# Layer 1's indirect row transfers paced by the expert blocks, and the second batch's gathers moved from layer 2 into layer 3

### What is the reference?

```python
def _L1_ffn_ref(hidden_states, norm_weight, router_w, sw1, sb1, sw2, sb2, ew1, eb1, ew2, eb2):
    ...
    probs = jax.nn.sigmoid(flat @ router_w.T)
    scores, idx = jax.lax.top_k(probs, TOPK)
    w = scores / (jnp.sum(scores, axis=-1, keepdims=True) + 1e-06)
    ...
    h = jnp.maximum(jnp.einsum('td,edh->teh', flat, ew1) + eb1[None, :, :], 0.0)
    eo = jnp.einsum('teh,eho->teo', h, ew2) + eb2[None, :, :]
    routed = jnp.einsum('teo,te->to', eo, comb)
    return shared + routed.reshape(b, s, -1)

def reference(...):
    ...
    xn = _layernorm(x, axis=-1)
    s = _L1_attn_ref(xn, ...)          # state-space recurrence
    g = _silu(_L1_ffn_ref(xn, ...))    # mixture of experts
    x = x + s * g
    ...                                # layers 2 and 3 in the same form
```

### What does the change do?

The second batch's scatter no longer goes out in one piece: chunk c goes out in block k = 12 + c, its first transfer after the first products of block k and its second after the second products of block k - 2. The first batch's gathers are issued in the same way in blocks 26 to 33, after the streams' steps of that block. The steps of T0 and N0 are placed some blocks later, those of T1 some units later in layer 3. The second batch's gathers leave the recurrence and are issued behind products of layer 3 of batch 0. The wait for the stored rows of batch 1 comes before the recurrence.

```diff
 BESIDE = {...
-          24: ("G0", "G0"), 25: ("G0", "G0"), 26: ("M1.1", "G0", "G0"), 27: ("M1.1", "G0", "G0"),
-          28: ("M1.0",), 29: ("M1.1",), 30: ("C1",), 31: ("T0",), 32: ("T0",), 33: ("M1.1", "T0"), 34: ("T0",),
-          35: ("T0",), 36: ("M1.0", "S1.0", "N0"), 37: ("S1.1", "N0"), 38: ("M1.1",), 39: ("S1.1", "N0"), 40: ("M1.0",),
-          41: ("S1.1", "N0"), 42: ("M1.1", "N0")}
+          26: ("M1.1",), 27: ("M1.1",),
+          28: ("M1.0",), 29: ("M1.1",), 30: ("C1",), 31: ("T0",), 33: ("M1.1",), 34: ("T0",),
+          35: ("T0",), 36: ("M1.0", "S1.0", "T0"), 37: ("S1.1", "T0"), 38: ("M1.1", "N0"), 39: ("S1.1", "N0"),
+          40: ("M1.0", "N0"), 41: ("S1.1",), 42: ("M1.1", "N0"), 43: ("N0",)}
+SCATTER, GATHER = range(12, 20), range(26, 34)
-LATER = {3: "T1", 4: "T1", 5: "T1", 6: "T1", 7: "T1"}
+LATER = {5: "T1", 7: "T1", 8: "T1", 9: "T1", 10: "T1"}
...
+                def paced(k, part):
+                    pool.wait_ge(*(at_of(0, "eo_k", k - 2) if part else at_of(0, "hb", k, 1)))
...
                     for name in BESIDE.get(k, ()):
                         advance(name)
+                    if k in SCATTER:
+                        c = k - SCATTER[0]
+                        if c == 0:
+                            pool.wait_ge(*at_of(1, "dest"))
+                        pool.wait_ge(*at_of(1, "tok", c // C, "read"))
+                        for part in range(2):
+                            paced(k, part)
+                            row_out(1, c, part)
+                    if k in GATHER:
+                        c = k - GATHER[0]
+                        if c == 0:
+                            for i in range(2):
+                                pool.wait_ge(rows_out_sem[i], 16 * NSB // 2)
+                        for part in range(2):
+                            paced(k, part)
+                            row_back(0, c, part)
                 pool.wait_ge(ready["two"], 32)
                 pool.wait_ge(*at_of(0, "eo_k", B * NBLK - 1))
+                for i in range(2):
+                    pool.wait_ge(rows_out_sem[i], 16 * NSB)
...
-                            if b == 0:
-                                advance("G1")
...
+                    if b == 0:
+                        pool.wait_ge(*at_of(0, "acc", 1))
+                        for c in range(2 * C):
+                            for k in range(2):
+                                step_i, part = divmod(2 * c + k, 3)
+                                unit = step_i - 1 if step_i else EP3
+                                if part < 2:
+                                    pool.wait_ge(*at_of(0, ("gate3", "up3")[part], 0, unit))
+                                else:
+                                    pool.wait_ge(*at_of(0, ("s3", "pt3")[step_i % 2], step_i // 2, 0))
+                                row_back(1, c, k)
```

More of the change, by code:

```diff
@@ L2437, in _, with row_out, row_back @@
                     nc.gpsimd.memset(tile, value).then_inc(*once.step(name))
+                def paced(k, part):
+                    pool.wait_ge(*(at_of(0, "eo_k", k - 2) if part else at_of(0, "hb", k, 1)))
+                def row_out(n, c, k):
+                    pool.indirect_dma_start(slots_in[n], bass.IndirectOffsetOnAxis(dest[:, n, k, c:c + 1], 0),
+                                            tok[:, c], None).then_inc(scattered[n], 16)
+                def row_back(n, c, k):
+                    pool.indirect_dma_start(fetched[:, c, k], None, slots_out[n],
+                                            bass.IndirectOffsetOnAxis(dest[:, n, k, c:c + 1], 0)).then_inc(
+                                                fetched_sem[c // C], 16)
                 def front():
@@ L2442, in front @@
                         yield
+                    if n:
+                        return
                     pool.wait_ge(ready["blank"], 16 * B)
@@ L2447, in front @@
                         for k in range(2):
-                            pool.indirect_dma_start(slots_in[n], bass.IndirectOffsetOnAxis(dest[:, n, k, c:c + 1], 0),
-                                                    tok[:, c], None).then_inc(scattered[n], 16)
+                            row_out(n, c, k)
                 def nothing(*g):
@@ L2461, in mamba @@
                         nc.gpsimd.tensor_tensor(xi[:, j, t], xi[:, j, t], sr[:, j, t], ALU.mult).then_inc(*step("z", g))
[L2463 to L2476, removed]
+                advance = streams(dict(F=front, S=nothing, C=nothing, M=mamba, T=nothing, N=nothing), now)
                 def store_rows(q):
```

### What did one profiled run look like?

One profiled execution on the slowest core, in us unless ns is written; L12 is line 12 of the kernel. 1 busy time (PEld: TensorE's weight loads), 2 busy tenths in 40 slices (PEclk: granted clock), 3 DMA queues, 4 the chain that ended last, 5 costly groups with the idle time before them and its releaser, 6 DMA issues. The chain is left out here.

```text
span 719.2 us, 12248 instructions
## 1 busy us (share of the span) xinstructions
PE 649.8 (90%) x4114; PEld 413.8 (58%) x4114; DVE 434.5 (60%) x940; ACT 365.2 (51%) x845; POOL 197.5 (27%) x194
## 2 busy tenths in 40 slices
PE   6999899999997998989987998898988998899896
PEld 2776443798767566656655544454656665544353
DVE  1835665475339346845767587756766575666654
ACT  4411584646574443576477343452567468353331
POOL 2000066027273004745557100000147136300000
PEclk9956899999999999979999999999999999999999
DMA  8900021255554211100000000000000000000000
GB/s 306 352 2 0 0 88 59 89 161 174 173 149 146 83 46 31 27 0 2 21 11 1 1 1 0 15 0 1 17 0 3 1 1 1 1 1 0 16 1 15
DMA packets 24044, 35.95 MB, mean 50 GB/s; under 512 B 2792, under 2 KB 14800, under 8 KB 23472
## 3 DMA queue, kind: packets, MB, share of 16 engines
q1 hardware_dynamic: 21008, 27.95, 11.9%
q0 software_dynamic: 2976, 7.21, 3.5%
HBM read 25.98 MB, written 9.18 MB: 49 GB/s over the span
## 5 line engine op out<-in xcount | busy, mean ns | idle before, releaser
L1157 ACT ACTIVATE arena<-bank 128x512 f32<-128x512 f32 (+8 forms) x224 | 125.6, 565 | 135.3 <-PE bank L544 62.3
L544 PE MATMUL bank<-arena,w 128*64 128x128 f32 (+2 forms) x528 | 147.2, 427 | 7.5 <-ACT arena L1157 6.6
L1157 ACT ACTIVATE arena<-bank,arena 128x128 f32<-128x128 f32 (+1 forms) x244 | 87.8, 386 | 95.3 <-PE bank L544 49.6
L544 PE MATMUL bank<-arena 64*128 64x256 f32 (+8 forms) x832 | 119.3, 346 | 2.3 <-ACT arena L1157 2.1
L544 PEld LDWEIGHTS bank<-arena 64*128 64x128 f32 (+4 forms) x832 | 79.9, 182 | 31.7 <-issue 14.5
L544 PE MATMUL bank<-xn_b,w 128*128 128x512 f32 (+1 forms) x192 | 93.0, 608 | 4.8 <-DVE arena L2358 3.5
L544 PEld LDWEIGHTS bank<-arena,w 128*128 128x128 f32 (+1 forms) x528 | 61.9, 165 | 44.6 <-issue 28.0
L544 PE MATMUL bank<-arena,work 128*128 128x128 f32 x624 | 81.9, 278 | 4.9 <-DVE arena L2096 2.7
L544 PEld LDWEIGHTS bank<-arena,work 128*128 128x128 f32 x624 | 75.6, 192 | 15.7 <-issue 14.2
L2448 POOL DMA_INDIRECT slots_in<-arena x32 | 33.8, 1056 | 98.8 <-ACT arena L1157 90.5
L2518 POOL TENSOR_TENSOR arena<-arena,g2s 128x512 f32<-128x512 f32 x16 | 16.9, 1058 | 156.1 <-ACT work L1157 110.9
(11 more groups left out here) (223 smaller groups left out, 895.5 us busy)
## 6 DMA issues: line engine op xcount, KB each, us to landing
work<-in_ew SPq DMA_DIRECT2D x46, 256.0 KB, 3.1
slots_in<-work SPq DMA_DIRECT2D x2, 1472.0 KB, 18.6
arena<-slots_in SPq DMA_DIRECT2D x10, 256.0 KB, 3.9
slots_out<-arena POOLq DMA_DIRECT2D x10, 256.0 KB, 2.8
w_ew<-in_ew SPq DMA_DIRECT2D x1, 2048.0 KB, 12.8
w<-in_p SPq DMA_DIRECT2D x1, 1840.5 KB, 10.0
w<-in_p SPq DMA_DIRECT2D x1, 1297.0 KB, 10.6
w<-in_p SPq DMA_DIRECT2D x1, 1092.0 KB
```

The costliest lines, as they stand in the source:

```text
L544: return nc.tensor.matmul(o, lhsT, rhs, start=start, stop=stop, skip_group_check=True)
L1157: return nc.scalar.activation(o, i, f, bias=bias, scale=scale, **kw)
```

### How long did it take before?

| | |
|---|---|
| median of three runs (lowest, highest) | 717.11 us (712.77, 724.51) |
| the profiled execution: its time, its span | 720.97 us, 719.2 us |
| mean granted TensorE clock | 0.963 |
| busy: TensorE, VectorE, ScalarE, GpSimd | 649.8, 434.5, 365.2, 197.5 us |
| scatter of batch 1, from first to last start | 158.01 to 177.48 us |
| gathers of batch 0 | 199.05 to 218.63 us |
| gathers of batch 1, between the `mix` products | 284.45 to 363.09 us |
| transfers to and from `slots_out`, issue to landing | 2.7 / 2.8 / 4.3 us (min / median / max) |
| TensorE busy in 158 to 180, 180 to 199, 199 to 220 and 220 to 236 us | 22.00, 18.98, 19.75 and 13.21 us |

### Faster or slower?

Slower: a run takes 1.7% more time than it did.

The changed kernel takes 731.36 us (median of 10 runs, 721.42 to 741.39) against 718.92 us (10 runs, 711.13 to 731.77): ratio 1.0173, 95% interval 1.0107 to 1.0239, some 12.4 us slower. I had forecast 719.7 us and a range of 711 to 727 us. On this one core the mean granted clock differs from run to run (0.939 to 0.971 in the runs of the changed kernel) and the time with it; the ratios leave the disturbed runs out, and single parts of the change are therefore judged by stretches of the traces between the same instructions.

A forecast was written before the change was run, and what follows sets the result against it. Where the change acts, TensorE was taken to bound the kernel. The terms summed as 717.1 + 3 - 0.9 + 0.5 = 719.7 us, 8 times in 10 between 711 and 727 us.

The forecast's parts named there:

- The scatter keeps its place, no wait hangs on it: 0 us: Layer 1, blocks 12 to 19: batch 1's scatter stays at 158 to 178 us and costs 0 us.
- The gathers: Layer 1, T0 in block 34: batch 0's gathers land late, TensorE loses 4.5 us, the old 2.8 us go; +3 us.
- Layer 2: Recurrence of both halves: the gathers between the products cost little, and that goes; -0.9 us.
- Layer 3: End of the unit loop: T1 ends later, among VectorE's routing steps; perhaps +0.5 us.

The follow-up runs named there:

- the move into layer 3 alone: The kernel before with only the second batch's gathers moved into layer 3, T1 later, and the stored-rows wait ahead of the recurrence; ratio 1.0068.
- layer 1's part alone: The changed kernel with the second batch's gathers back between layer 2's products, T1 in its old units, no stored-rows wait before the clearing; ratio 1.0056.

### Why was the prediction wrong?

The main cause: in the expert blocks of layer 1, which TensorE works through almost without a gap, the paced transfers arrive later than the steps that need them, and TensorE waits twice, 3.8 us for the first rows of batch 1 and 5.4 instead of 2.8 us for the gathered rows of batch 0. Behind each wait it works for some us at the lower clock. Between the same instructions the first costs 6.3 us (28.73 against 22.41 us; I had forecast 0) and the second 6.9 us (56.81 against 49.91 us; I had forecast 3). Together that is 13.2 us, as much as layer 1 grew by in the two profiled executions (13.1 us); the medians of the whole differ by 12.4 us.

- **"The scatter keeps its place, no wait hangs on it: 0 us" was wrong; this is the step that failed.** I put the old scatter and the blocks 12 to 19 into the same stretch of time and took that for the same end. Measured against the blocks, the last transfer starts 6.1 us later (11.37 against 5.29 us after the transposition of blocks 20 to 22): it begins about 3.1 us later, since block 12 comes after the destinations are known, and takes 2.9 us longer, since two stores of rows and the pacing lie in between. In the kernel before, TensorE reached the first rows of batch 1 7.5 us after that last start. The rows need 5.3 us of that to land in `slots_in` and to be read back (175.81 to 181.13 us in the changed kernel), so 2.2 us were to spare. A delay of 6.1 us then makes a wait of 3.9 us; 3.8 us was measured. The same sum fits two other kernels. With the gathers put back and the scatter left paced the last transfer starts 10.20 us after that transposition, which gives a wait of 2.7 us, and 2.6 us was measured. With the paced scatter begun three blocks earlier it starts after 6.43 us, and there was no wait. With the scatter alone put back in one piece, the wait and the low clock were gone (22.41 us, as before). So it is the end of the scatter that counts, not that it is spread.
- **The gathers were predicted rightly in mechanism and wait.** I had GpSimd first do the products z and then ten gathers, and TensorE losing 4.5 us in place of 2.8 us; it waited 5.4 us. Counted from the transposition of blocks 31 to 34, TensorE was to go on after 26.3 us (206.71 to 233 us) and did after 26.8 us (205.28 to 232.08 us). I put the net loss at 3 us; the wait grew by 2.6 us. With these gathers and the steps T0 and N0 put back, the wait was 2.6 us and the stretch 5.7 us shorter.
- **The term that was missing in both is the clock.** I priced a wait by its length. Behind the wait of 3.8 us the granted clock was 0.50 (1.2 GHz), and eight products took 1.91 in place of 1.06 us, until about 187 us: 6.3 - 3.8 = 2.5 us. Behind the wait of 5.4 us it was low until about 241 us: 6.9 - 2.6 = 4.3 us. The waits took 6.4 us and the clock 6.8 us. One trace of each of the eight kernels bears on whether the clock follows the wait or just happens to fall there. At the first rows of batch 1 it was 0.50 in both kernels that waited 3.7 us or more, and full in the one that waited 2.6 us and in all five that did not wait. Behind the wait for T0 it fell to 0.50 in all four that waited 5.3 us or more, while at 2.6 to 2.8 us it stayed full in two and dipped for a short while in two. The Trainium skill, TensorE: Matmul & The Clock Gate, Part 1, under "What's actually happening", says that the low rate is the default state and that activity releases it. The rows behind the long waits agree: the clock is low there and rises again while TensorE works. The 24 us from 36 to 60 us in the kernel before do not: TensorE was busy throughout and the clock stayed at 0.50. The rows of short waits go either way.
- **Layer 2: right that it is small; of the 0.9 us about 0.4 us shows.** From the fourth product to the first weighting it is 8.49 us without the gathers and 8.47 us with them; from the first to the fourth product 13.11 against 13.48 us, from the fifth to the eighth 18.99 us in both. The other 3.0 us by which layer 2 is shorter in the profiled execution lie between the fourth and the fifth product, where the kernel before ran at low clock. That is not put down to the gathers: the clock is low there in three of the five kernels without them too.
- **Layer 3: right place, wrong size.** I gave 0.5 us to the later steps of T1. They make TensorE's wait for the scaled attention rows 2.9 instead of 1.1 us; with these steps alone moved, in the kernel before, the stretch to batch 1 took 149.14 us against 147.05 us with them in their old units and the clock full. Not the transfers: none was moved there. In the changed kernel that stretch took 149.77 us.
- **The wait for the stored rows, which I left out,** now stands ahead of the clearing of the seeded tile, and TensorE waits 2.4 us for layer 2's first product where it waited 0.8 us. With the move into layer 3 alone this made the way from the last row transposition to that product 1.2 us longer (27.85 against 26.61 us). In the changed kernel as a whole the way is no longer than before (26.42 us), for with layer 1's part alone it is shorter, 24.75 us.

What stays open: how the 12.4 us divide in the whole time. The ratios of the kernels with one part undone or done alone lie between 1.001 and 1.010, but their intervals are about 1% to either side and overlap; the division is shown by the stretches of the traces only, one execution each. With layer 1's part alone, both waits and the low clock behind them are in the trace, but by its ratio of 1.0056 (interval 0.9988 to 1.0125) they cost 9 us at the most, and its executions spread from 716.54 to 735.17 us: the 13.2 us of the traces are not shown to be in every execution. Nor was a kernel tried in which the low clock is held off while the wait stays; that the waits cause the clock's part rests on the eight traces.

### What carries over to other kernels?

When transfers are moved, compare their end with the instruction that needs them, counted from a landmark both kernels share, and not from the start of the span: here 7.5 us lay between them, of which the rows' own way took 5.3 us, and a delay of 6.1 us made a wait of 3.8 us while the times on the page looked alike (last start 177.48 us before, 175.81 us after). When GpSimd's queue is rationed to one pair of transfers per block, and a pair (2.5 us) costs more than a block without steps beside it (1.8 us), it falls behind, and everything else in the queue, stores and products, is then part of the delay. Where TensorE is busy nearly all the time, a wait of several us can cost well over its length, since the work behind it ran at the lower clock for a while here (3.8 us of waiting cost 6.3 us).

### What did the runs show of the hardware?

The clock was not low behind long waits only. In three of the kernels it stood at 0.50 for some us early in the expert blocks, behind waits of 0.7 us or less which the kernel before had as well, at full clock; the same work took 15.4 in place of 10.5 us in two of them. In layer 0, which no kernel here changes, the profiled execution of before ran at 0.50 from 36 to 60 us, with TensorE busy for all of these 24 us by the profile. The six kernels of the experiments had 0.50 there too, from 36 to at least 52 us; the changed kernel had it for a shorter time only, and its first transfer comes 7.8 us earlier than in the kernel before. Spans of single profiles were therefore misleading (4.7 us apart where the medians are 12.4 us apart).

An indirect transfer of 128 rows mostly held GpSimd for 0.94 to 0.97 us; in the changed kernel its data landed 2.2 us (scatter) and 2.6 us (gather) after the issue, by the median. The Trainium skill, Perfetto Trace Analysis, section "DMA Instruction — SWDGE (GPSIMD)", says that the end the profiler gives such an instruction is that of writing the descriptors and not of the transfer; the numbers fit that, as the data land more than 1 us behind the end.
